# Feed-forward phases: norm and tile end partly on ScalarE and GpSimd, VectorE's side work in fixed quarters

## The edit

The normalization of a block, `(x - mean) * isd`, becomes `x * isd + (-mean * isd)` on ScalarE, for which VectorE makes the second factor in one 128x4 operation (`isd_dve`). The last step of a tile, one VectorE operation that scales and adds the residual, becomes a scaling on ScalarE and an addition on GpSimd. The queue `side` is replaced by a table (`slots`): VectorE's side work stands behind quarters 0 and 1 of given chunks, ScalarE's behind quarters 2 and 3. The `turn` steps go from chunks 4 to 7 to chunks 7 to 10, and the loads of the next rows and residuals to chunk 10.

```diff
...
         self.avn = self.qs[:, :, :, :].rearrange("p g a s -> p g (a s)").bitcast(F32)
 
 
-def rsqrt_dve(e, p, out, x, scale, eps, mult, w):
+def rsqrt_dve(e, p, out, x, scale, eps, mult, w, done=None, key=None):
 
     V = p.V
     v, g, t = w[:, 0, :], w[:, 1, :], w[:, 2, :]
...
         e.scalar_tensor_tensor(t, t, -0.5, v, ALU.mult, ALU.mult).then_inc(*V.up())
         yield
         e.wait_ge(*V.now())
-        e.scalar_tensor_tensor(out if n == 2 else g, t, 1.5, g, ALU.add, ALU.mult).then_inc(*V.up())
+        e.scalar_tensor_tensor(out if n == 2 else g, t, 1.5, g, ALU.add, ALU.mult).then_inc(
+            *(done.up(key) if done and n == 2 else V.up()))
         yield
 
 
...
         self.added, self.silu_done, self.h_made = (p.sign(n + x) for x in ("added", "silu_done", "h_made"))
         self.h1_made, self.h2_made, self.down_done = (p.sign(n + x) for x in ("h1_made", "h2_made", "down_done"))
         self.y_copied, self.squared, self.x_out = (p.sign(n + x) for x in ("y_copied", "squared", "x_out"))
+        self.isd_made, self.rms_made, self.y_scaled = (p.sign(n + x) for x in ("isd_made", "rms_made", "y_scaled"))
         self.ring, self.Y = Ring(p.b[0:4]), p.b[4:8]
         if self.deq:
             self.pk_in, self.sc_in, self.vec_in, self.mk_out, self.w_out = (
...
         deq, ph = self.deq, self.ph
         if deq:
             yield "scales",
-            yield "norm", 0, 99
+            yield from self.norm_v(0)
+            yield from self.norm_a(0)
             yield "decode", 0, 99
             yield "scaled", 0
             yield "scaled", 1
             yield "decode", 1, 99
-        else:
-            yield "norm", 0, 0
         for c in range(KC):
             yield "turn", 0, c
         yield "load", 1
...
             for m in range(3):
                 yield "weight", m
             yield "vectors",
-        side = []
         for tt in range(NT):
             first = deq and tt == 0
-            delay = 2 if tt == 0 and not deq else 0
+            slots = self.slots(tt)
             for i in range(IC):
                 n = tt * IC + i
                 for c in range(KC):
...
                         yield "group", tt, i, c, u
                     for u in (1, 0) if c == 0 else (0, 1):
                         yield "evac", tt, i, c, u
-                        for _ in range(2 if tt == NT - 1 and i > 5 else 1):
-                            if side:
-                                yield side.pop(0)
                     if c == 0 and n:
                         yield "h1", n - 1
                     if c == 1 and n:
...
                     d = 4 * n + c - LAG
                     if d >= 0:
                         yield "down", d // 4, d % 4
-                        if d % (4 * IC) == 4 * IC - 1:
-                            side += self.finish(d // (4 * IC))
+                    yield from slots.get((i, c), ())
                     if first and i + 1 < IC and c < 3:
                         yield "weight", 3 * (i + 1) + c
                     if first and c == 0 and i == 0:
...
                     if first and c and i + 3 < IC:
                         yield "decode", i + 3, 5 if c < 3 else 99
                     if tt + 1 < NT:
-                        if c == 1 and 0 <= i - delay - 4 < 4 and not first:
-                            yield "turn", tt + 1, i - delay - 4
+                        if c == 1 and i >= IC - 4 and not first:
+                            yield "turn", tt + 1, i - IC + 4
                         if i == IC - 1 and first:
                             yield "turn", tt + 1, c
                 if n == 0:
                     yield "settle",
                 yield "silu", n
-                if i == (5 if first else delay) and tt + 1 < NT:
-                    side += [("norm", tt + 1, 1)] * 24
-                if i == (IC - 1 if first else 8 + delay):
+                if i == IC - 1:
                     yield "residual", tt
                     if tt + 2 < NT:
                         yield "load", tt + 2
-                if tt == NT - 1 and i == 3 and ph == 0:
+                if tt == NT - 1 and i == 1 and ph == 0:
                     yield "ahead",
-                    side += [("ahead_norm",)] * 48
                 if deq and tt in (2, 3) and i >= 3 and i - 3 + 8 * (tt - 2) < IC:
                     yield "keep", i - 3 + 8 * (tt - 2)
         n = NT * IC
...
         yield "h2", n - 1
         for d in range(4 * n - LAG, 4 * n):
             yield "down", d // 4, d % 4
-        side += self.finish(NT - 1)
-        yield from side
-
-    def finish(self, tt):
-        out = []
-        for tb in range(4):
-            out += [("square", tt, tb), ("none",), ("none",)]
-        return out + [("rms", tt)] * 12 + [("last", tt, tb) for tb in range(4)]
+        yield from self.finish_a(NT - 1) + self.finish_v(NT - 1) + self.finish_y(NT - 1)
+
+    def norm_v(self, tt):
+        return [("stat", tt, tb) for tb in range(4)] + [("isd", tt)] * 13
+
+    def norm_a(self, tt):
+        return [("apply", tt, tb) for tb in range(4)]
+
+    def finish_a(self, tt):
+        return [("square", tt, tb) for tb in range(4)]
+
+    def finish_v(self, tt):
+        return [("rms", tt)] * 12
+
+    def finish_y(self, tt):
+        return [("last", tt, tb) for tb in range(4)]
+
+    def slots(self, tt):
+
+
+        out = {}
+
+        def place(events, quarters, counts):
+            events = list(events)
+            for at, k in zip(quarters, counts):
+                out.setdefault(at, []).extend(events[:k])
+                events = events[k:]
+            assert not events
+
+        def v(*chunks):
+            return [(i, c) for i in chunks for c in (0, 1)]
+
+        def a(*chunks):
+            return [(i, c) for i in chunks for c in (2, 3)]
+
+        if tt + 1 < NT:
+            first = self.deq and tt == 0
+            steps = self.norm_v(tt + 1)
+            place(steps[:4], v(6, 7) if first else v(1, 2), (1, 1, 1, 1))
+            place(steps[4:], v(8, 9) if first else v(3, 4), (4, 2, 4, 3))
+            place(self.norm_a(tt + 1), a(9, 9) if first else a(5, 6), (2, 2) if first else (1, 1, 1, 1))
+        elif self.ph == 0:
+            place([("ahead_norm",)] * 48, v(3, 4, 7, 8, 9, 10), (4,) * 12)
+        if tt:
+            place(self.finish_a(tt - 1), a(2, 3), (1, 1, 1, 1))
+            place(self.finish_v(tt - 1), v(5, 6), (4, 2, 4, 2))
+            place(self.finish_y(tt - 1), a(7, 8), (1, 1, 1, 1))
+        return out
 
     def evacuated(self, tt, i, c, u):
 
...
                 if tt:
                     e.wait_ge(*f.x_out.at((tt - 1, tb)))
                 e.activation(p.ysb[tb][:, :], f.Y[tb], ACT.Copy).then_inc(*f.y_copied.up((tt, tb)))
+        elif what == "apply":
+            tt, tb = at
+            x = p.xb[tb][:, :]
+            e.wait_ge(*f.isd_made.at(tt))
+            e.activation(x, x, ACT.Identity, scale=p.rs[:, tb:tb + 1], bias=p.w4[:, 0, tb:tb + 1]).then_inc(
+                *f.normed.up((tt, tb)))
+        elif what == "last":
+            tt, tb = at
+            y = p.ysb[tb][:, :]
+            e.wait_ge(*f.rms_made.at(tt))
+            e.activation(y, y, ACT.Copy, scale=p.r4[:, tb:tb + 1]).then_inc(*f.y_scaled.up((tt, tb)))
         elif what == "square":
             tt, tb = at
             e.wait_ge(*f.y_copied.at((tt, tb)))
-            if tt:
-                e.wait_ge(*f.x_out.at((tt - 1, 3)))
             if f.squared.n:
                 e.wait_ge(*f.squared.now())
             e.activation(p.junk[:, :], p.ysb[tb][:, :], ACT.Square, accum_out=p.ss[:, tb:tb + 1]).then_inc(
...
     V = p.V
     gens, kept = {}, {}
     for what, *at in f.plan:
-        if what == "norm":
-            tt, k = at
-            if k == 0:
-                continue
-            if tt not in gens:
-                gens[tt] = norm_dve(e, p, 0, f.x_in.at(tt), f.normed, (tt,))
-            for _ in range(k):
-                next(gens[tt], 0)
+        if what == "stat":
+            tt, tb = at
+            e.wait_ge(*f.x_in.at(tt))
+            e.bn_stats(p.st[:, tb, :], p.xb[tb][:, :]).then_inc(*V.up())
+            e.wait_ge(*V.now())
+            e.bn_aggr(p.mv[:, tb, :], p.st[:, tb, :]).then_inc(*V.up())
+        elif what == "isd":
+            tt = at[0]
+            if ("n", tt) not in gens:
+                gens["n", tt] = isd_dve(e, p, f, tt)
+            next(gens["n", tt])
         elif what == "decode":
             i, k = at
             if ("d", i) not in gens:
...
             tt = at[0]
             if ("r", tt) not in gens:
                 e.wait_ge(*f.squared.at((tt, 3)))
-                gens["r", tt] = rsqrt_dve(e, p, p.r4[:, :], p.ss[:, :], 1.0 / D, 1e-6, 0.5, p.w5)
-            next(gens["r", tt], 0)
-        elif what == "last":
-            tt, tb = at
-            x = p.xr[tb][:, :]
-            e.wait_ge(*V.now())
-            e.wait_ge(*f.res_in.at(tt))
```

(17 more changed lines are left out.)

## What the kernel has to compute

```python
x = x + 0.5 * ffn(layernorm(x))       # x is (2, 2048, 512) float32, 4096 rows of 512
x = x + attention(layernorm(x))       # 16 heads of 32, causal
x = x + 0.5 * ffn(layernorm(x))

def ffn(x):                           # the same fp4 weights both times
    gate_up = x @ w_gu.T              # w_gu (2 * 1408, 512): fp4 values times a scale per group of 128
    h = silu(gate) * up
    y = h @ w_down.T                  # w_down (512, 1408)
    return y / sqrt(mean(y * y, -1) + 1e-6)
```

## Baseline

| what | value |
|---|---|
| median of three runs | 2979.56 us (2964.86 to 2983.48) |
| the profiled execution | 2964.9 us, span 2963.1 us |
| granted TensorE clock, mean | 0.975 of full speed |
| PE busy | 2716.4 us, 92% |
| DVE busy | 2157.6 us, 73% |
| ACT busy | 1381.1 us, 47% |
| POOL busy | 1494.4 us, 50% |
| 2400 to 2963 us, second feed-forward phase: PE, DVE, ACT, POOL busy | 525.9, 407.7, 277.0, 299.8 us of 563 |
| there, DVE's normalization of a 128x512 block (L106) | 0.66 us each |
| there, DVE's emptying of a bank (L109) | 0.74 to 0.75 us each |
| there, ACT's scaling out of or within SBUF | 0.63 to 0.68 us each |

### Its profile

One profiled execution on the slowest core, in us unless ns is written; L12 is line 12 of the kernel. 1 busy time (PEld: TensorE's weight loads), 2 busy tenths in 40 slices (PEclk: granted clock), 3 DMA queues, 4 the chain that ended last, 5 costly groups with the idle time before them and its releaser, 6 DMA issues.

```text
span 2963.1 us, 39754 instructions
## 1 busy us (share of the span) xinstructions
PE 2716.4 (92%) x14559; PEld 1623.7 (55%) x14559; DVE 2157.6 (73%) x3834; ACT 1381.1 (47%) x2667; POOL 1494.4 (50%) x1015
## 2 busy tenths in 40 slices
PE   6799999997998999988899899999988999999998
PEld 4677777775773333322277523332324777777776
DVE  8877777777758777777287587777763777777765
ACT  4444554544213555555522245555554354544554
POOL 5555555553222665555732145555557355555554
PEclk8999999998999999999999999999999999999999
DMA  2022201121022010200140300211003401111101
GB/s 58 15 88 75 113 33 35 43 81 62 29 50 54 5 45 5 59 5 2 37 150 29 89 16 5 45 30 35 4 3 141 172 15 43 43 43 43 43 29 43
DMA packets 75713, 142.12 MB, mean 48 GB/s; under 512 B 18783, under 2 KB 22394, under 8 KB 75390
## 3 DMA queue, kind: packets, MB, share of 16 engines
q1 hardware_dynamic: 75518, 139.58, 15.0%
HBM read 74.00 MB, written 37.22 MB: 38 GB/s over the span
## 4 chain that ended last, share of the span: by engine, by line
PE 55%; DVE 22%; ACT 9%; issue 6%; POOL 2%; SPq 1%; DMA 1%; POOLq 0%; ACTq 0%; DVEq 0%
PE pp L94 42%; PE ps L94 13%; DVE sb L109 9%; ACT sb L100 8%; DVE sb L115 3%; DVE sb L106 3%; DVE sb L103 2%; DVE sb L121 2%; POOL sb L103 2%; SPq L133 1%; DVE sb L118 1%; DVE sb L112 1%; DMA sb<-xa 1%; PE ps L97 0%; DVE sb L124 0%
## 5 line engine op out<-in xcount | busy, mean ns | idle before, releaser
L94 PE MATMUL pp<-sb,sb 128*128 128x512 f32 (+8 forms) x11154 | 2221.4, 435 | 130.3 <-ACT sb L100 33.9
L103 POOL TENSOR_TENSOR sb<-sb,sb 128x512 f32<-128x512 f32 (+6 forms) x998 | 1486.9, 1507 | 1453.4 <-ACT sb L100 594.1
L94 PEld LDWEIGHTS pp<-sb,sb 128*128 128x128 f32 (+3 forms) x11154 | 1196.3, 143 | 855.8 <-ACT sb L100 196.7
L100 ACT ACTIVATE sb<-pp 128x512 f32<-128x512 f32 (+4 forms) x1434 | 674.2, 548 | 546.7 <-PE pp L94 528.7
L94 PE MATMUL ps<-sb,sb 128*128 128x512 f32 (+5 forms) x2862 | 765.9, 362 | 72.3 <-DVE sb L109 25.1
L100 ACT ACTIVATE sb<-sb 128x512 f32<-128x512 f32 (+3 forms) x468 | 300.9, 649 | 680.2 <-DVE sb L109 559.5
L94 PEld LDWEIGHTS ps<-sb,sb 128*128 128x128 f32 (+3 forms) x2862 | 382.0, 148 | 413.7 <-DVE sb L115 197.8
L115 DVE TENSOR_REDUCE sb<-ps 128x1 f32<-128x512 f32 (+3 forms) x754 | 488.4, 670 | 156.4 <-PE ps L94 154.7
L109 DVE SCALAR_TENSOR_TENSOR sb<-ps,sb,sb 128x512 f32<-128x512 f32 x437 | 321.5, 745 | 139.1 <-PE ps L94 121.3
L109 DVE SCALAR_TENSOR_TENSOR sb<-pp,sb,sb 128x512 f32<-128x512 f32 x443 | 324.4, 743 | 119.6 <-PE pp L94 106.2
L115 DVE TENSOR_REDUCE sb<-pp 128x1 f32<-128x512 f32 (+2 forms) x366 | 243.0, 664 | 80.2 <-PE pp L94 79.5
(11 more groups left out here) (19 smaller groups left out, 360.9 us busy)
## 6 DMA issues: line engine op xcount, KB each, us to landing
sb<-sb SPq DMA_DIRECT2D x192, 128.0 KB, 2.4
sb<-L_attn_X SPq DMA_DIRECT2D x64, 256.0 KB, 4.0
sb<-xa SPq DMA_DIRECT2D x64, 256.0 KB, 5.3
sb<-xc SPq DMA_DIRECT2D x64, 256.0 KB, 4.3
xa<-sb SPq DMA_DIRECT2D x32, 256.0 KB, 2.0
xc<-sb SPq DMA_DIRECT2D x32, 256.0 KB, 3.7
out<-sb SPq DMA_DIRECT2D x32, 256.0 KB, 2.0
dg<-sb SPq DMA_DIRECT2D x11, 512.0 KB, 8.7
```

The costliest lines, as they stand in the source:

```text
L94: return self.e.matmul(*a, **k) if self.e else self
L100: return self.e.activation(*a, **k) if self.e else self
L103: return self.e.tensor_tensor(*a, **k) if self.e else self
```

## Measured

The edit saved 2.4% of the run time.

The kernel now takes 2900.01 us (median of 4 runs, 2896.05 to 2912.05), against 2972.21 us before (4 runs on the same chip). The ratio is 0.9755, with a 95% interval of 0.9726 to 0.9785: 2.45% faster. The profiled execution has a span of 2895.1 us against 2963.1 us, 68.0 us less.

What follows compares the result with a forecast made beforehand. TensorE bounds the feed-forward, held up by VectorE's late emptying of banks. About 4.3 us in each of some 13.5 tiles (58 us), less 2 to 3 us at the ends, takes 2980 us to 2925 us, between 2892 and 2962.

Steps and rivals of the forecast that it cites:

- What bounded the kernel: Feed-forward: TensorE sets the time, VectorE empties banks late; a tile takes 79.1 us over a 72.4 us floor, losing 6.7 us.
- The gain by tile: Each of some 13.5 full feed-forward tiles gets back about 4.3 us of TensorE's loss, 58 us in all.
- the forecast of 55 us: Whole kernel: 58 us gained in the tiles, less 2 to 3 us at the ends, from 2980 to 2925 us.
- what was forecast (2 to 2.5 us): Loss left in each tile, from the transposed blocks and VectorE's small chained steps: 2 to 2.5 us.
- Where the gain comes from: Taking 5.6 and 2.6 us off VectorE per tile removes the 2.7 us burst at its end and most of the norm's loss.
- the 5.6 us: Four VectorE operations of 1.4 us in each tile, counted as work that the change takes off VectorE.
- That side work belongs beside the quarters in which VectorE empties few banks: VectorE's remaining side work moves beside quarters in which it empties no bank or one; no separate size given.
- The transposed blocks: Four per tile still need a copy and a subtraction before their bank is free; left, with small steps, 2 to 2.5 us.
- The strongest way to the other side: GpSimd's added adds delay products; with ScalarE's scalings, 3 us a tile or more lost, near 3010 us; slower by over 1%: 0.06.
- The tail: At the kernel's two ends, the longer way through ScalarE and GpSimd costs 2 to 3 us.

## Looking back

### Why the prediction was right, and for which reasons not

The measured 2900.0 us lie in the range of 2892 to 2962 us, and the kernel became faster as forecast. Point by point:

**What bounded the kernel: right.** The forecast said that TensorE sets the pace of the feed-forward and loses about 6.7 us a tile to late emptied banks. Undisturbed, the chain has 9.52 us for three half chunks (2433.83 to 2443.35 us in the new kernel), 3.17 us each, and 0.44 us for a transposed block. So the floor is 22 x 3.17 + 4 x 0.44 = 71.6 us, not 72.4, and the loss was 79.1 - 71.6 = 7.5 us a tile. The forecast read the 79.1 us from a tile of the shorter kind. In two of five tiles of each phase the granted clock fell for some microseconds, and the tile took 80.6 to 80.7 us; the mean was 79.7 us.

**The gain by tile: mis-sized.** Forecast was 4.3 us a tile in 13.5 tiles, 58 us. Measured are 5.5 us in a tile with the clock at 1.00, and 6.1 us on average (79.7 to 73.6) in both phases, since no such tile of the new kernel had a lower clock. But only ten distances from tile to tile gained it, five in each phase: 61 us, of which about 6 us are the four tiles with the lower clock (1.5 us each). The last tile of the first phase, where the first norm of attention runs beside, gave another 7 us. The spans differ by 68 us, the medians by 72. That the forecast of 55 us came so near is in part luck: the gain of a tile was too small (4.3 for 6.1 us) and was multiplied by too many tiles (13.5 for ten). What is left of the loss, 73.6 - 71.6 = 2.0 us, is what was forecast (2 to 2.5 us), but it was put down to the transposed blocks and the small steps, and most of it is GpSimd's.

**Where the gain comes from: this step failed.** The forecast's first cause was that 5.6 + 2.6 us of VectorE's work (the last steps and the normalizations) leave it in each tile. With those eight operations put back on VectorE in the same places of the table, the kernel took 2904.6 us (ratio 0.9786) and a tile 75.0 us. With them moved to ScalarE and GpSimd but in the old queue's order, it took 2962.0 us (0.9965) and a tile 78.0 us. The main cause of the measured gain is therefore the order of the work: the table in place of the queue, which gives each side operation its own quarter of a given chunk, is worth 4.1 of the 5.5 us a tile, the move of the operations 1.1 us under the queue and 1.4 us under the table. The old queue put one side operation behind every emptied bank, so eight in a chunk, until it was empty. In such chunks whichever engine had the burst filled up: VectorE before, which was busy in all of the 7.3 us from 2527.8 us at the tile's end, while 23 matmuls ended instead of 34; GpSimd with the operations moved, which ran seven operations in a row for 8.79 us.

**Part of the 5.6 us was no work.** The forecast took 1.44 us for each of VectorE's last steps from the row. That was 0.74 us of work and 0.70 us of being held up by GpSimd's additions; with the table the same instruction took 0.74 us on VectorE. So 2.8 us a tile of "work to be moved" was a collision that the place alone removes. The normalizations lost less in this way: 0.66 us each before, 0.61 us with the table.

**That side work belongs beside the quarters in which VectorE empties few banks: not so as a rule.** With the eight operations on VectorE behind quarters 0 and 1, in which it empties no bank or one, a tile took 76.4 us; behind quarters 2 and 3 it took 75.0 us. Quarters 0 and 1 were filled with the small chained steps already; those that are scalar_tensor_tensor on four columns slowed from 336 to 599 ns each on average.

**The transposed blocks.** Put from chunks 4 to 7 into chunks 7 to 10, with the load of the next rows and nothing else changed, the tile went from 79.1 to 78.1 us (mean of five: 79.7 to 79.0) and the kernel to 2956.5 us (0.9956). Their place is a small part of the cause, up to 1.0 us a tile. That run left one block of four beside the tile's last steps, and TensorE waited 2.3 us a tile for it, as before; so it doesn't test what parting all four would give.

**The strongest way to the other side: the mechanism was real, the size too large.** The forecast feared 3 us a tile or more beyond the gain from GpSimd's added work. (Its 3010 us doesn't follow: 13.5 x 3 = 40 us on 2980 us make 3020 us.) Five GpSimd operations in a row, 6.3 us, do delay the product and with it ScalarE's emptying in two chunks of each tile. With the additions spread over four chunks and the load of the rows moved ahead, the tile fell by 1.3 us to 72.3 us.

**The tail.** The 2 to 3 us expected for the longer way at the two ends don't show in the new kernel: from the last tile's first transposes to the end it is 119.6 us, and 139.6 - 3 x 6.35 = 120.6 us before, where these transposes came three chunks (of 6.35 us undisturbed) earlier. At the start the first transpose came at 11.3 instead of 10.6 us. With the operations moved but the queue kept, the stretch from the last tile's first transposes to the end took 144.2 us against 139.6, so there a longer end does show, of 4.5 us.

What stays open: how the table's 4.1 us are shared between the collisions avoided (up to 2.8 us of VectorE's time a tile), the late transposed blocks (up to 1.0 us) and the mere spacing. With the eight operations on VectorE behind quarters 0 and 1, VectorE has 20.9 us a tile of side operations (105 us in five tiles), in the kernel before 21.1 us, and the tile is still 2.7 us shorter. If the late blocks give 1.0 us of that, some 1.7 us are left for the spacing (an estimate); no run parted them further. Why the granted clock fell in four of ten tiles of the profiled execution before, and in none of the new kernel's, is not shown either.

### What to carry to other kernels

Where a bottleneck engine waits for banks although the engine that empties them is far from full on average, look at windows of one period: it is the density of side work in single chunks that counts, and spacing it may give more than moving it to an idle engine, which only moves the burst. Take the price of an operation from a place where nothing is beside it, and compare it with its mean: a difference hints at a collision, and a change of place can get it back, if it doesn't put another operation in the way. Look at the granted clock of each tile before two of them are compared: here a tile with and one without a fall differed by 1.5 us. When a step is made later, follow what waits for it in the DMA queue, since a load behind it in order moves with it.

### What the runs showed of the hardware

- One VectorE operation with two SBUF operands of 128x512 took 742 ns on average with the table and 1442 ns with the queue, where it met GpSimd's additions. Small VectorE operations on 128x4 took 0.16 us on average in one group of the new kernel and 1.25 us in another; in the kernel with the eight operations back on VectorE behind quarters 0 and 1, two of them took 2.50 us together beside GpSimd's additions. GpSimd's own addition went from 1.29 to 1.68 us when VectorE's had started first. VectorE's emptying of a bank, whose first operand is in PSUM, stayed at 0.74 to 0.75 us in every run.
- The granted clock of a stretch in the first tile, with the same order of work, was 1.00 in one kernel's profiled execution and 0.71 in another's; so PE ran at 2.4 GHz throughout in the one and partly at the lower level of 1.2 GHz in the other. In the 20 us ahead of it PE had been busy 13.9 us in one and 13.6 us in the other, at a clock of 0.83 and 0.80. The first tile ended 11.6 us later in the second, more than the difference of 9.6 us between the medians that the run was to show; the time of a tile, read from the trace, was the steadier measure.
- In the kernel before, the granted clock fell in some tiles soon after the stall at the tile's end, to 0.91 and 0.75 in the two stretches of 5 us from 2450 us. PE had been busy 4.9 of the 7.2 us up to 2453.9 us. In the next tile, after 5.0 of 7.3 us (2527.8 to 2535.1 us), it stayed at 1.00. A tile with such a fall took 80.6 to 80.7 us, one without 79.1 us.
